# Linear attention with a mixture of experts: the normaliser transposed in 32 by 32 blocks on VectorE

### Which function is being tuned?

```python
# _L0_attn_ref: 16 heads of width 16, q and k through elu + 1
num = einsum('bhd,bhde->bhe', q_i, kv_sum)        # kv_sum, k_sum: running sums over the tokens
den = sum(q_i * k_sum, axis=-1, keepdims=True)
out_i = num / (den + 1e-8)
# x = x + attn(layernorm(x)) @ Wo.T
# x = x + shared_mlp(n) + sum over experts of cw * mlp_e(n),  n = layernorm(x)
#   8 experts and one shared, hidden 128; 2 of 4 groups, then 4 experts, chosen by a sigmoid router
```

### What does the change do?

`den_turn` and `spread` leave TensorE. VectorE's own transpose, which turns each block of 32 by 32 in its place, takes `cum` to `block_t` (the space of `compare`), the sums and the reciprocal work on that, and after `wide` a second VectorE transpose writes `num_t`, which `mult` then multiplies by the numerator in place. ScalarE's copy out of PSUM (`spread`) goes. The lists are written anew: the steps 0 and 1 and the last steps (from t = 16) have lists of their own (`FIRST`, `LAST`), the order within the step and the banks are other ones. SyncE issues the constants behind the loads of two sequences and six pieces of weights, and ScalarE runs one small Tanh before it waits for them.

```diff
-BANK: ("den_turn", 0): 1, ("den_turn", 1): 1, ("spread", 0): 4, ("spread", 1): 1, ...
+BANK: no entries for them; the other 52 assigned anew
...
+BEGIN, END = 2, B
+def program(engine):
+    step = entries(STEP[engine])
+    middle = [(name, i, t - lag) for t in range(BEGIN, END) for name, i, lag in step if 0 <= t - lag < B]
+    return entries(FIRST[engine]) + middle + entries(LAST[engine])
...
+FIRST["POOL"]: rstd1.0.0 piece.2.0 piece.3.0 rstd1.0.1 piece.4.0 qk.0.0 piece.5.0 ...
+FIRST["SP"]: load_x.0.0 piece.0.0 piece.1.0 load_x.0.1 piece.2.0 piece.3.0 piece.4.0 piece.5.0 consts.0.0 piece.7.0 ...
...
+            act.wait_ge(zeros_set, 1)
+            nc.scalar.activation(warm[:, :], v_win[:, 0, 0, 1, :], ACT.Tanh)
             act.wait_ge(small_in, 48)
...
 # ScalarE
-                elif name == "spread":
-                    act.wait_ge(filled, FILLED["spread", i, b])
-                    nc.scalar.activation(cum[:, i, :], bank[BANK["spread", i]][:, :], ACT.Copy)\
-                        .then_inc(drained[BANK["spread", i]], 1)
...
 # VectorE
-                    ins = nc.vector.tensor_reduce(den[:, :, :].rearrange("p s h -> p (s h)"),
-                                                  bank[BANK["den_turn", i]][:, :].rearrange("p (a d) -> p a d", d=DH),
-                                                  AX.X, ALU.add)
+                elif name == "den":
+                    dve.wait_ge(qk_done, QK["qk", i, b])
+                    wait(dve, rden_wide, WIDE, "wide", i, b - 1)
+                    link(nc.vector.transpose(block_t, cum[:, i, :]))
+                    link(nc.vector.tensor_reduce(den[:, :], block_t.rearrange("p (a d) -> p a d", d=DH), AX.X, ALU.add))
+                    link(nc.vector.tensor_scalar(den[:, :], den[:, :], ATT_EPS, None, ALU.add))
+                    nc.vector.reciprocal(rden[:, i, :], den[:, :]).then_inc(rden_done, 1)
+                elif name == "spread":
+                    dve.wait_ge(rden_wide, WIDE["wide", i, b])
+                    wait_filled(dve, "turn", 2, b - 1)
+                    wait_filled(dve, "turn", 3, b - 1)
+                    wait(dve, at_lo_done, AT_LO, "at", i, b - 1)
+                    nc.vector.transpose(num_t[:, i, :], cum[:, i, :]).then_inc(rden_spread, 1)
                 elif name == "mult":
...
-                    nc.vector.tensor_tensor(num_t[:, i, :], cum[:, i, :], bank[BANK["o", i]][:, :], ALU.mult)\
+                    dve.wait_ge(rden_spread, SPREAD["spread", i, b])
+                    nc.vector.tensor_tensor(num_t[:, i, :], num_t[:, i, :], bank[BANK["o", i]][:, :], ALU.mult)\
                         .then_inc(drained[BANK["o", i]], 1)
...
 # TensorE
-                elif name == "den_turn":
-                    pe.wait_ge(qk_done, QK["qk", i, b])
-                    for s in range(SUBS):
-                        last = nc.tensor.transpose(bk[:, s * P:(s + 1) * P], cum[:, i, s * P:(s + 1) * P], ident)
-                    last.then_inc(filled, 1)
-                elif name == "spread":
-                    pe.wait_ge(rden_wide, WIDE["wide", i, b])
-                    for s in range(SUBS):
-                        last = nc.tensor.transpose(bk[:, s * P:(s + 1) * P], cum[:, i, s * P:(s + 1) * P], ident)
-                    last.then_inc(filled, 1)
```

More of the change, by code:

```diff
@@ L52 @@
[L52 to L58, removed]
@@ L87 @@
[L87 to L94, removed]
+BEGIN, END = 2, B
+STEP = {
+    "PE": """
+        up.5.3 wo.1.2 wo.0.2 gate.6.3 down.0.3 scores.1.1 down.1.3 down.2.3 up.6.3 gate.7.3 gate.8.3 state.1.1
+        down.3.3 turn.2.2 turn.3.2 up.7.3 up.8.3 down.4.3 scores.2.1 values.0.1 values.1.1 router.0.2
+        inter.0.1 down.5.3 inter.1.1 scores.3.1 turn.1.0 turn.0.0 down.6.3 gate.0.2 gate.2.2 q.0.0 up.2.2
+        k.0.0 down.7.3 up.0.2 gate.1.2 k.1.0 k_turn.0.0 values.2.1 values.3.1 weights_turn.0.2 scores.0.0
+        up.1.2 inter.2.1 inter.3.1 q.1.0 k_turn.1.0 v.1.0 gate.4.2 down.8.3 v.0.0 up.4.2 up.3.2 gate.3.2
+        gate.5.2 state.0.0
+        """,
+    "ACT": """
+        split.3.3 split.4.3 gate.6.3 gate.7.3 split.5.3 turn.2.2 turn.3.2 gate.8.3 split.6.3 ln1_apply.0.0
+        turn.1.0 split.7.3 route.0.2 turn.0.0 split.8.3 gate.0.2 gate.2.2 q.0.0 wide.1.1 k.0.0 q_split.0.0
+        gate.1.2 k.1.0 k_turn.0.0 weights_turn.0.2 at.0.1 split.0.2 q.1.0 at.1.1 k_turn.1.0 split.1.2 v.0.0
+        split.2.2 q_split.1.0 gate.4.2 v.1.0 gate.3.2 gate.5.2 wide.0.0
+        """,
+    "POOL": """
+        split.2.3 weigh.5.3 weigh.3.3 weigh.4.3 split.3.3 rstd2.0.2 split.4.3 split.5.3 weigh.7.3 weigh.6.3
+        rstd1.0.0 weigh.8.3 split.6.3 split.7.3 split.8.3 split.0.2 qk.0.0 weigh.1.2 qk.1.0 weigh.2.2
+        split.1.2
+        """,
+    "DVE": """
+        wo.1.2 wo.0.2 ln2_stats.0.2 mask.6.1 mask.4.1 gate.6.3 mask.7.1 ln2_apply.0.2 mask.5.1 up.6.3
+        state.1.1 gate.7.3 up.7.3 gate.8.3 turn.2.2 up.8.3 turn.3.2 ln1_stats.0.0 mask.9.1 mask.8.1 router.0.2
+        mask.10.1 spread.0.1 mask.11.1 mult.0.1 mask.15.1 mask.12.1 mask.13.1 turn.1.0 turn.0.0 mask.14.1
+        gate.0.2 route.0.2 gate.2.2 rank0.0.2 q.0.0 up.0.2 up.2.2 k.0.0 rank1.0.2 gate.1.2 k.1.0 cum.0.0
+        mask.1.0 mask.3.0 spread.1.1 mask.2.0 mask.0.0 cum.1.0 mult.1.1 up.1.2 at.0.1 q.1.0 result.0.3 den.0.0
+        den.1.0 at.1.1 gate.4.2 up.4.2 gate.3.2 gate.5.2 state.0.0 up.3.2 up.5.2
+        """,
+    "SP": """
+        load_x.0.0 cw_store.0.2 cw_load.1.2 cw_load.3.2 cw_load.0.2 store.0.3 cw_load.5.2 cw_load.4.2
+        cw_load.2.2 cw_load.7.2 cw_load.6.2
+        """,
+}
@@ new lines @@
+FIRST = {
+    "PE": """
+        turn.1.0 turn.0.0 k.0.0 k.1.0 q.0.0 q.1.0 k_turn.0.0 v.1.0 scores.0.0 v.0.0 scores.1.0 turn.1.1
+        state.0.0 k_turn.1.0 turn.0.1 state.1.0 values.0.0 inter.0.0 scores.2.0 k.0.1 inter.1.0 values.1.0
+        q.0.1 scores.3.0 k.1.1 q.1.1 values.2.0 inter.2.0 inter.3.0 values.3.0 scores.0.1 k_turn.0.1 v.0.1
+        v.1.1 state.0.1 k_turn.1.1
+        """,
+    "ACT": """
+        piece.0.0 piece.1.0 ln1_apply.0.0 piece.2.0 turn.0.0 turn.1.0 piece.3.0 piece.4.0 k.0.0 piece.5.0
+        q.0.0 k.1.0 q.1.0 q_split.0.0 v.1.0 piece.6.0 ln1_apply.0.1 k_turn.0.0 wide.0.0 piece.7.0 v.0.0
+        piece.8.0 turn.1.1 q_split.1.0 k_turn.1.0 turn.0.1 k.0.1 q.0.1 piece.9.0 k.1.1 wide.1.0 piece.10.0
+        at.0.0 q.1.1 q_split.0.1 v.0.1 at.1.0 k_turn.0.1 v.1.1 q_split.1.1 k_turn.1.1 wide.0.1
+        """,
+    "POOL": """
+        rstd1.0.0 piece.2.0 piece.3.0 rstd1.0.1 piece.4.0 qk.0.0 piece.5.0 piece.6.0 piece.7.0 qk.1.0 qk.0.1
+        qk.1.1 piece.8.0 piece.9.0 piece.10.0
+        """,
+    "DVE": """
+        ln1_stats.0.0 piece.0.0 piece.1.0 ln1_stats.0.1 turn.0.0 turn.1.0 k.0.0 cum.0.0 q.0.0 k.1.0 q.1.0
+        den.0.0 mask.1.0 mask.0.0 mask.2.0 cum.1.0 mask.7.0 mask.6.0 turn.1.1 mask.4.0 mask.3.0 state.0.0
+        turn.0.1 mask.5.0 state.1.0 den.1.0 mask.11.0 mask.8.0 mask.10.0 mask.9.0 spread.0.0 k.0.1 mult.0.0
+        cum.0.1 mask.15.0 mask.13.0 q.0.1 mask.14.0 k.1.1 mask.12.0 spread.1.0 at.0.0 q.1.1 cum.1.1 mult.1.0
+        mask.1.1 mask.0.1 mask.3.1 den.0.1 at.1.0 mask.2.1 state.0.1 den.1.1
+        """,
+    "SP": """
+        load_x.0.0 piece.0.0 piece.1.0 load_x.0.1 piece.2.0 piece.3.0 piece.4.0 piece.5.0 consts.0.0 piece.7.0
+        piece.8.0 piece.9.0 piece.6.0
+        """,
+}
@@ new lines @@
+LAST = {
+    "PE": """
+        up.5.13 wo.1.14 wo.0.14 down.0.13 down.1.13 gate.6.13 down.2.13 scores.1.15 down.3.13 up.6.13
+        gate.7.13 turn.3.14 turn.2.14 up.8.13 gate.8.13 up.7.13 router.0.14 values.0.15 values.1.15
+        scores.2.15 down.4.13 gate.0.14 down.5.13 inter.0.15 state.1.15 scores.3.15 inter.1.15 down.6.13
+        down.7.13 up.0.14 values.2.15 up.2.14 gate.1.14 gate.3.14 inter.2.15 gate.2.14 weights_turn.0.14
+        values.3.15 inter.3.15 down.8.13 up.1.14 up.3.14 down.0.14 wo.1.15 wo.0.15 gate.6.14 up.6.14 up.4.14
+        gate.4.14 down.1.14 gate.5.14 up.5.14 gate.8.14 down.2.14 gate.7.14 turn.3.15 up.7.14 turn.2.15
+        down.3.14 down.4.14 router.0.15 up.8.14 up.0.15 gate.1.15 down.5.14 gate.0.15 down.6.14 down.7.14
+        up.2.15 weights_turn.0.15 gate.2.15 up.1.15 down.8.14 up.3.15 gate.4.15 up.4.15 gate.8.15 gate.3.15
+        gate.5.15 down.0.15 down.1.15 up.5.15 gate.6.15 up.6.15 down.2.15 gate.7.15 up.7.15 up.8.15 down.3.15
+        down.4.15 down.5.15 down.6.15 down.7.15 down.8.15
+        """,
+    "ACT": """
+        split.4.13 split.3.13 gate.6.13 wide.1.15 split.5.13 turn.2.14 turn.3.14 gate.8.13 split.6.13
+        gate.7.13 gate.0.14 split.7.13 route.0.14 split.0.14 split.8.13 gate.3.14 weights_turn.0.14 gate.2.14
+        at.0.15 gate.1.14 at.1.15 split.3.14 split.1.14 gate.6.14 split.2.14 gate.4.14 gate.5.14 split.4.14
+        gate.7.14 split.5.14 turn.2.15 turn.3.15 split.6.14 gate.8.14 route.0.15 split.7.14 gate.0.15
+        split.8.14 weights_turn.0.15 gate.2.15 gate.1.15 split.0.15 split.1.15 gate.3.15 gate.4.15 split.2.15
```

(149 more changed lines are left out.)

89 lines of the change are left out of this document (7 added, 82 removed).

### Where does the old version spend its time?

The page is one execution under the profiler, slowest core; times in us unless marked ns, Lnnn a source line. Parts: engine busy times, 40 slices in busy tenths (PEclk is TensorE's granted clock), DMA queues, the critical chain, the costliest instruction groups (busy, mean ns, idle before and its releaser), DMA issues.

```text
span 1129.0 us, 23113 instructions
## 1 busy us (share of the span) xinstructions
PE 1080.8 (96%) x8944; PEld 937.1 (83%) x8944; DVE 817.4 (72%) x1762; ACT 447.7 (40%) x812; POOL 444.7 (39%) x366
## 2 busy tenths in 40 slices
PE   1779999999999999999999999999999999999998
PEld 1667888888888888888888888888888888888887
DVE  2878787768767777777777777777776777777652
ACT  3544334443443435333453433444344343432232
POOL 4310533524244352524434243352434434243545
PEclk9898999999999999999999999999999999999999
DMA  5000201112020121201112120111202012110311
GB/s 209 1 20 7 89 2 58 57 48 66 8 88 20 48 67 39 75 1 58 57 48 66 34 78 4 51 64 49 66 2 87 27 48 66 37 59 1 94 48 66
DMA packets 38075, 56.92 MB, mean 50 GB/s; under 512 B 3280, under 2 KB 20432, under 8 KB 37968
## 3 DMA queue, kind: packets, MB, share of 16 engines
q1 hardware_dynamic: 37968, 55.45, 15.6%
HBM read 46.78 MB, written 8.65 MB: 49 GB/s over the span
## 4 chain that ended last, share of the span: by engine, by line
PE 91%; DVE 4%; DMA 1%; ACT 1%; issue 1%; POOL 1%; SPq 0%; DVEq 0%; POOLq 0%; ACTq 0%
PE bank L727 49%; PE y_bank L727 18%; PE bank L825 6%; PE bank L839 6%; PE bank L772 2%; PE bank L853 2%; PE bank L812 2%; PE bank L876 1%; PE bank L865 1%; PE bank L879 1%; PE bank L860 1%; DVE scores L618 1%; PE bank L805 1%; DMA out_y<-x_mid 1%; DMA cw_all<-in_w_qkvo 1%
## 5 line engine op out<-in xcount | busy, mean ns | idle before, releaser
L517 POOL TENSOR_TENSOR et<-et,cw_all 128x512 f32<-128x512 f32 x128 | 164.4, 1290 | 258.0 <-DVE et L713 248.5
L521 POOL TENSOR_TENSOR h_lo<-et,h_hi 128x512 fp32r<-128x512 f32 x144 | 188.9, 1317 | 119.0 <-ACT h_hi L481 117.5
L727 PE MATMUL bank<-xt_hi,wg_hi 128*128 128x512 f32 x576 | 234.5, 407 | 0.8 <-DVE scores L618 0.8
L727 PE MATMUL bank<-xt_hi,wg_lo 128*128 128x512 f32 x576 | 226.7, 394 | 0.0
L727 PE MATMUL bank<-xt_lo,wg_hi 128*128 128x512 f32 x576 | 225.7, 392 | 0.0
L472 ACT ACTIVATE et<-bank 128x512 f32<-128x512 f32 x144 | 85.3, 592 | 259.7 <-POOL h_lo L521 197.6
L618 DVE TENSOR_TENSOR scores<-bank,cst 128x512 f32<-128x512 f32 x256 | 165.4, 684 | 29.5 <-PE bank L825 28.4
L727 PE MATMUL y_bank<-wd_hi,h_hi 128*128 128x256 f32 x576 | 168.6, 293 | 0.0
L727 PE MATMUL y_bank<-wd_lo,h_hi 128*128 128x256 f32 x576 | 162.5, 282 | 0.0
L727 PE MATMUL y_bank<-wd_hi,h_lo 128*128 128x256 f32 x576 | 161.9, 281 | 0.0
L707 DVE SCALAR_TENSOR_TENSOR et<-et,bank 128x512 f32<-128x512 f32 x144 | 97.8, 680 | 87.1 <-ACT et L472 87.0
(11 more groups left out here) (119 smaller groups left out, 1973.1 us busy)
## 6 DMA issues: line engine op xcount, KB each, us to landing
cw_all<-cw_dram SPq DMA_DIRECT2D x128, 256.0 KB, 3.8
x_in<-in_x SPq DMA_DIRECT2D x16, 512.0 KB, 3.9
out_y<-x_mid SPq DMA_DIRECT2D x16, 512.0 KB, 3.4
scores<-in_w_gate_up SPq DMA_DIRECT2D x4, 512.0 KB, 8.9
cw_all<-in_w_qkvo SPq DMA_DIRECT2D x2, 512.0 KB, 6.5
x_mid<-in_w_down SPq DMA_DIRECT2D x1, 512.0 KB, 10.4
cw_all<-in_w_down SPq DMA_DIRECT2D x1, 512.0 KB, 5.9
x_mid<-in_w_gate_up SPq DMA_DIRECT2D x1, 256.0 KB, 9.7
```

The costliest lines, as they stand in the source:

```text
L517: nc.gpsimd.tensor_tensor(et[:, i % ET, :], et[:, i % ET, :], cw_all[:, (i - 1) % CW, :], ALU.mult)\
L521: nc.gpsimd.tensor_tensor(h_lo[:, i % HR, :], et[:, i % ET, :], h_hi[:, i % HR, :].bitcast(f32), ALU.subtract).then_inc(h_lo_done, 1)
L727: ins = nc.tensor.matmul(dst, l, r, start=first and n == 0, stop=last and n == 2, skip_group_check=shared)
```

### How long did it take before?

| what | value |
|---|---|
| time, median of 3 runs | 1129.57 us (1126.47 to 1132.13) |
| the profiled execution: its own time / its span | 1130.74 us / 1129.0 us |
| TensorE matmul busy | 1080.8 us, 96% of the span |
| VectorE / ScalarE / GpSimd busy | 817.4 / 447.7 / 444.7 us (72 / 40 / 39%) |
| chain that ended last, by engine | TensorE 91%, VectorE 4%, DMA, ScalarE and GpSimd 1% each |
| mean granted TensorE clock | 0.991 of full speed |
| first TensorE instruction of the work | 21.67 us, a transpose that had waited for ScalarE's `ln1_apply` |
| on the chain before it | 13.24 to 18.17 us two GpSimd weight subtractions, 18.17 to 19.22 `rstd1`, 19.45 to 21.54 `ln1_apply` |
| last TensorE instruction ends | 1124.2 us, then VectorE 0.69 us and the last store |

### Faster or slower?

New time over old: 0.9688, so faster.

The kernel after takes 1093.93 us (median of 4, 1093.22 to 1095.06), the kernel before 1129.19 us (median of 4). The ratio is 0.9688, with a 95% interval of 0.9662 to 0.9714: 35.3 us less.

What follows compares the result with a forecast made beforehand. The prediction took TensorE to bound the kernel and summed 1129.6 - 24 (transposes) + 3 (late drains) - 4 (start) = 1104.6 us, rounded to 1104, 8 times in 10 between 1090 and 1117.

Steps and rivals of the forecast that it cites:

- The price of the transposes: On TensorE: 64 groups of four transposes leave, about 0.39 us each, 25 us in all, of which 24 us counted.
- VectorE's price: 64 transposes of 128 by 512 at 0.7 to 1.3 us, 3 to 5 us per sequence; VectorE some 54 of 64.5 us.
- Whatever leaves TensorE shortens the kernel as long as the other engines keep up: Steady stretch: TensorE is busy 65.61 of 66 us, VectorE 49.77, so work taken off TensorE shortens the kernel.
- The 3 us added for late drains: VectorE, in order, waits for GpSimd and ScalarE inside its list and drains banks later: 3 us more.
- The way to the other side, 1138 us: VectorE drains score banks late; TensorE loses over 2 us per step more than it gains; near 1138 us; slower 0.05.
- The start, minus 4 us: First steps: `rstd1` ahead of GpSimd subtractions worth 4.9 us, constants landing later, own lists: 4 us less.
- The end, "nothing": End of the kernel: stays bound by TensorE, so no time gained or lost.

### Why the time fell by 35 us and not by 25, and what the prediction had wrong

**The main cause** is TensorE's time for the 256 transposes, together with lists and banks that let it count. When 256 transposes were added to TensorE in the kernel after, with no new wait, it took 1121.6 us instead of 1093.9: 27.6 us. But when the transposes were moved to VectorE with the lists and banks of before, the kernel took 1128.9 us, as before (ratio 0.9995, interval 0.9978 to 1.0013). The two are not in conflict: both are needed, and neither share can be named alone. The lists and the banks (41 of the 54 that stay are other ones) were always changed together, so which of the two is needed is not shown.

**The price of the transposes: right, a little small.** The prediction took 0.36 and 0.43 us for four, 25 us in all, and counted 24. Measured: 27.6 us, 0.108 us each.

**VectorE's price: right, at the low end.** It was forecast at 0.7 to 1.3 us for a transpose of 128 by 512, 3 to 5 us per sequence, and some 54 us of work per step. The trace lists 0.70 us for each, 2.8 us per sequence, and VectorE is busy 54.8 of 66 us. The upper bound came from an operation with a mean of 1.06 us, `at_lo`; its median in the kernel before is 0.69 us, so a few long ones had raised the mean. The Trainium skill, Vector Engine (DVE) Microarchitecture Reference, "The reshape front-end and per-opcode configuration", says that the 32 by 32 array sustains one element per cycle and lane; at the 0.96 GHz that the Trainium skill's Trainium Kernel Development and Optimization gives for VectorE ("NeuronCore Architecture"), 512 elements would be an estimate of 0.53 us. The trace agrees with that as a floor: an operation follows 0.62 us after a transpose's start.

**"Whatever leaves TensorE shortens the kernel as long as the other engines keep up": this step failed.** It compared busy shares. With the lists of before, VectorE was busy for only 76% of the span and TensorE still stood without work for 62.7 us instead of 48.2: it waited for score banks (6.6 us against 2.1 between 30 and 170 us) and for the attention state (3.9 us against none), which VectorE, working through its list in order, drained later. Of the 1.8 us that 16 transposes are worth in a step, 0.8 came through, and filling and draining the pipeline grew by 7 us. The profiled execution was still 5.7 us shorter than that of the kernel before (1123.3 against 1129.0 us), the medians are equal. The granted clock covers that difference: over all executions its median is 0.989 against 0.9945, some 6 us of lost clock more, where the two profiled ones had 0.990 and 0.991. So of the 27.6 us, 14.5 went into time without work and some 6 into a lower clock; for the remaining 7 us no cause is shown.

**The 3 us added for late drains: not there in the kernel after.** From 170 to 975 us TensorE was without work for 5.8 us before and 3.1 us after, and for 11.3 us with the transposes moved under the lists of before. The new lists removed what the move would have cost: with the new common list for every step, the mean step is 65.4 us instead of 66.5.

**The way to the other side, 1138 us: half there with the old lists only.** It said that VectorE would drain the score banks so late that TensorE loses more in every step than it gains. With the lists of before the waits for score banks did come (6.6 us against 2.1 between 30 and 170 us), but a step still became 0.8 us shorter. The sum did not fit its words either: 2 us lost beyond the gain in 16 steps would end near 1162 us, and 1138 us is a net loss of 0.5 us per step.

**The start, minus 4 us: the term was too small and its reason did not count.** The reason was `rstd1` ahead of GpSimd work worth 4.9 us, against constants that land later. Both show in the traces. TensorE's first transpose starts at 20.05 us against 21.67, and with the first loads in their old order at 13.57 us. But the first projection starts at 25.07 us before, at 24.75 after and at 24.35 with the old loads, and that kernel took 1094.1 us, the same as the kernel after: VectorE's list puts the statistics of the second sequence, 4.5 us in the kernel after, ahead of the split that the projection needs. What counts is the order of the rest of the first two steps: run from the common list they cost 17.8 us, with the first projection at 24.75 us too. In that kernel TensorE did 167 matmuls between 30 and 60 us instead of 257, at a granted clock of 0.72 of full speed instead of 1.00. Against the kernel before the clock brings less: in its profiled execution the lost clock is 10.2 us against 4.4 after, but over 22 further executions it is 6.2 us, so the clock is worth about 2 of the 35 us.

**The end, "nothing": failed.** It was read as bound by TensorE because its last 50 us have no gap. That held for the lists of before; for the new common list it doesn't. The last steps run from it cost 12.2 us more than their own list, with TensorE busy 17.6 to 17.9 of 20 us where it is busy 20.0 in the kernel after. With both ends from the common list the kernel took 1123.6 us, so the whole rest of the change keeps 5 us of its gain without them.

**The sum.** By the medians, 35.3 us less, where 25 were forecast. With the transposes' work added back to TensorE 27.6 of them go, and the kernel is still 7.6 us faster than before (1121.6 against 1129.2). These 7.6 us are not in the ordinary step, which is then 67.2 us long and was 67.0 to 67.1; they lie in the start, the end, the clock and a few longer steps of the kernel before (three of twelve took 67.8 to 68.5 us, one of them at a lower clock). So the forecast missed 3.6 us in the price of the transposes, 3 us of drains that the new lists avoid, and 3.6 us in what it took for the start and the end.

### What carries over to other kernels?

Before work is taken off the bound engine and given to one that works in order, look for what that engine drains: the busy share (76% here) does not say whether it will be there in time. Here the lists and banks made the difference between 27 us gained and none. A list tuned for the steady step can be a poor one for filling and draining the pipeline: here it cost 17.8 us at the start and 12.2 us at the end, together more than the transposes themselves. Look at the granted clock of every execution, and not of the profiled one alone, before a part of the gain is put down to it. Measure each part with the others kept: added alone to the finished kernel, and moved alone in the old one, the same 256 transposes were worth 27.6 and 0 us.

### What did the runs show of the hardware?

VectorE's smallest operations grew to over 1 us where GpSimd was at work. In the kernel after an addition of 128 by 4 usually takes 0.17 us. Here are VectorE and then GpSimd around 583 us (start us, us):

```profile
583.56 1.26 DVE L606 TENSOR_TENSOR m_sum<-stats 128x4 f32<-128x4 f32 x1
584.75 0.15 DVE L607 TENSOR_TENSOR m_dif<-stats 128x4 f32<-128x4 f32 x1
584.82 1.26 DVE L608 TENSOR_TENSOR v_sum<-stats 128x4 f32<-128x4 f32 x1
```

```profile
582.28 2.52 POOL L584 TENSOR_TENSOR et<-et,cw_all 128x512 f32<-128x512 f32 x2
584.76 1.29 POOL L588 TENSOR_TENSOR h_lo<-et,h_hi 128x512 fp32r<-128x512 f32 x1
```

The first ends at 584.82, with GpSimd's second `et`; the other at 586.08, with `h_lo`. The mean of that addition went from 246 ns before to 608 ns after, that of the addition of a constant to `den` from 210 to 604 ns, while `at_lo` fell from 1057 to 705 ns: a new order seems to move such meetings about. The Trainium skill, SBUF — State Buffer, "Who interferes with whom", says that a VectorE instruction with two SBUF inputs contends with a GpSimd instruction that reads SBUF; both additions shown have such inputs, and the trace agrees. The addition to `den` has a single tensor as input and grew all the same: one that took 1.34 us from 571.46 us ended at 572.80, where a GpSimd `h_lo` ended at 572.75. Of VectorE's 57.6 us of growth 45.1 are the transposes. The sums `m_sum` and `v_sum` and the addition to `den` grew by 37.3 us together, and `cum`, `at_lo` and `num_t` (L739) became 23.1 us shorter; that GpSimd caused it is shown only for the additions named here.
